# Order of work in a fused attention and mixture-of-experts kernel: rough scores one tile less ahead, loads of biases further ahead

### What does this kernel compute?

```python
sa, ca, ga, sb, cb, gb = modulation(silu(c) @ wmod)         # per sequence
h = layernorm(x) * (1 + ca) + sa                            # 512 x 128
q, k, v = h @ Wq, h @ Wk, h @ Wv                            # 16 heads of 64
w = softmax(q k^T + position_bias)                          # bias by bucket of the distance
x = x + ga * ((w v) @ Wo)
h = layernorm(x) * (1 + cb) + sb
x = x + gb * (top-1 of 2 experts(h) + shared expert(h))     # hidden size 512
```

### Which lines change?

Five things move; no instruction is added or removed.

- `rough_scores(it + 2, 1)` and its `tops` leave the end of an iteration (and the part ahead of the loop) for the start of the next one.
- Within an iteration, the first projection stands between scores 0 and 1, scores 2 and 3 follow each other, the second half of `attend(it - 1, 1)` follows the first score of head 1, and the turning of the context moves from before score 2 to after score 3 of head 1. VectorE and ScalarE follow this order.
- The DMA queue loads the biases of a pair one iteration sooner; the rows of maxima come first in an iteration.
- GpSimd makes the low part of FFN weight block 1 an iteration sooner.
- At the last pair, the matmul that spreads the gates follows the first two half scores, and VectorE gates the output weights after two bands.

```diff
             spread(1)
+            biases_in(sp, 1)
             load_pair(4)
             for it in range(PAIRS):
                 if it < LAST:
-                    biases_in(sp, it + 1)
+                    max_rows_in(it + 1)
+                if it + 2 < PAIRS:
+                    biases_in(sp, it + 2)
+                    spread(it + 2)
                 if it + 5 < PAIRS:
                     load_pair(it + 5)
-                if it < LAST:
-                    max_rows_in(it + 1)
-                if it + 2 < PAIRS:
-                    spread(it + 2)
...
                 if it == LAST - 2:
                     ffn_weights_lo(0)
+                    ffn_weights_lo(1)
                 if it == LAST - 1:
-                    ffn_weights_lo(1)
                     ffn_weights_lo(2)
...
-                exponentials(it, 0, (0, 1))
+                exponentials(it, 0, (0,))
                 if project:
                     pair_hi_part(it + 2, 0)
+                exponentials(it, 0, (1,))
...
+                exponentials(it, 1, (2, 3))
                 context_out(it - 1)
-                exponentials(it, 1, (2, 3))
...
-            tops(2, 1)
             v_lo_part(2)
             for it in range(1, LAST - 1):
                 scaled_context(it - 1, 0)
                 if it == 3:
                     gates_from_mod()
+                tops(it + 1, 1)
                 band(it, 0, 0)
+                pair_lo_part(it + 2, 0)
                 band(it, 0, 1)
                 tops(it + 1, 2)
-                pair_lo_part(it + 2, 0)
                 band(it, 0, 2)
+                band(it, 0, 3)
                 tops(it + 1, 3)
-                band(it, 0, 3)
                 pair_lo_part(it + 2, 1)
...
                 band(it, 1, 3)
-                tops(it + 2, 1)
...
+            last_band(0, 0, 0)
+            last_band(0, 0, 1)
             gate_out_weights()
-            for kt in (0, 1, 2):
-                last_band(0, 0, kt)
+            last_band(0, 0, 2)
...
             scores(0, 1, 2)
-            rough_scores(2, 1)
             scores(0, 1, 3)
...
                 more = it + 2 < PAIRS
+                rough_scores(it + 1, 1)
                 scores(it, 0, 0)
+                if more:
+                    project(it + 2, 0)
                 scores(it, 0, 1)
                 if it >= 2:
                     out_product(it - 2)
                 rough_scores(it + 1, 2)
-                if more:
-                    project(it + 2, 0)
                 scores(it, 0, 2)
+                scores(it, 0, 3)
                 attend(it - 1, 1, FRONT)
-                scores(it, 0, 3)
                 rough_scores(it + 1, 3)
                 if more:
                     project(it + 2, 1)
+                scores(it, 1, 0)
                 attend(it - 1, 1, BACK)
-                scores(it, 1, 0)
                 turn_tops(it + 1)
                 scores(it, 1, 1)
                 if more:
+                    project(it + 2, 2)
                     rough_scores(it + 2, 0)
-                if more:
-                    project(it + 2, 2)
-                turn_context(it - 1)
                 scores(it, 1, 2)
                 attend(it, 0, FRONT)
                 scores(it, 1, 3)
-                if more:
-                    rough_scores(it + 2, 1)
+                turn_context(it - 1)
                 attend(it, 0, BACK)

+            last_scores(0, 0, 0)
+            last_scores(0, 0, 1)
             pe.wait_ge(diag_done, 3)
             pe.wait_ge(ctx_out, LAST - 1)
             pe.matmul(TURN[:, 0:3 * P], ones[:, :], gate_diag[:, :], start=True, stop=True).then_inc(spread_gate, 1)
-
-            last_scores(0, 0, 0)
-            last_scores(0, 0, 1)
             out_product(LAST - 2)
```

More of the change, by code:

```diff
@@ L1120, in _ @@
                 band(it, 1, 3)
-                tops(it + 2, 1)
             n = LAST - 1
             scaled_context(n - 1, 0)
+            tops(LAST, 1)
             band(n, 0, 0)
@@ L1128, in _ @@
             band(n, 0, 2)
+            band(n, 0, 3)
             tops(LAST, 3)
-            band(n, 0, 3)
             scaled_context(n - 1, 1)
```

### What did one profiled run look like?

How to read it: one execution, slowest core, us unless ns; L and a number is a source line. 1 busy time by engine, 2 the same in 40 slices (tenths; PEclk the granted TensorE clock), 3 DMA queues, 4 the chain that set the end, 5 groups by cost and what they waited for, 6 DMA issues and landing times.

```text
span 139.4 us, 4128 instructions; the slowest of 8 cores (137.7 to 139.4 us)
## 1 busy us (share of the span) xinstructions
PE 129.7 (93%) x1480; PEld 79.4 (57%) x1480; DVE 111.3 (80%) x256; ACT 86.6 (62%) x268; POOL 88.9 (64%) x116
## 2 busy tenths in 40 slices
PE   6998987979999999999999999999979989999990
PEld 2253342437466547356546654754748768799990
DVE  0847976997989998998998999898466478887772
ACT  4226365875766768477666865896837563677750
POOL 1416025797589869588968976997999964053110
PEclk9999999999999999999999999999999999999999
DMA  4994799977754785793692388289200000000011
GB/s 110 240 192 136 194 165 209 220 153 168 98 120 110 154 140 113 173 134 52 135 221 41 83 163 152 51 186 203 38 0 5 5 0 0 5 2 2 7 38 38
DMA packets 11925, 14.82 MB, mean 106 GB/s; under 512 B 1472, under 2 KB 8032, under 8 KB 11904
## 3 DMA queue, kind: packets, MB, share of 16 engines
q1 hardware_dynamic: 11616, 14.33, 50.5%
q10 hardware_dynamic: 288, 0.23, 0.8%
HBM read 7.69 MB, written 0.55 MB: 59 GB/s over the span
## 4 chain that ended last, share of the span: by engine, by line
PE 72%; DVE 10%; DMA 6%; ACT 4%; issue 3%; SPq 1%; POOL 1%; DVEq 0%; ACTq 0%; POOLq 0%
PE twin L1388 7%; PE twin L1399 7%; PE twin L1254 5%; PE twin L1432 5%; PE twin L1433 4%; PE twin L1434 4%; PE twin L1370 4%; DMA exp_bias<-bias_scratch 4%; PE twin L1504 2%; PE twin L1299 2%; PE twin L1707 2%; PE twin L1498 2%; DMA far_scratch<-far_stage 2%; PE twin L1682 2%; PE twin L1704 2%
## 5 line engine op out<-in xcount | busy, mean ns | idle before, releaser
L584 POOL TENSOR_TENSOR probs_lo<-probs 128x512 f16<-128x512 f32 x55 | 56.8, 1047 | 15.6 <-DVE probs L1022 14.1
L1012 DVE TENSOR_REDUCE row_max<-twin 128x2 f32<-128x1024 f32 x28 | 34.0, 1218 | 1.0 <-PE twin L1370 1.0
L733 ACT ACTIVATE probs<-twin 128x294 f32<-128x294 f32 (+2 forms) x84 | 22.6, 308 | 13.9 <-PE twin L1399 13.7
L1022 DVE TENSOR_TENSOR probs<-twin,exp_bias 128x218 f32<-128x218 f32 (+1 forms) x56 | 23.5, 427 | 7.0 <-ACT twin L735 5.8
L1432 PE MATMUL twin<-v_hi,probs 128*128 128x65 f16 x224 | 23.1, 194 | 0.0
L1433 PE MATMUL twin<-v_lo,probs 128*128 128x64 f16 x224 | 23.1, 193 | 0.0
L1434 PE MATMUL twin<-v_hi,probs_lo 128*128 128x65 f16 x224 | 23.0, 193 | 0.0
L1432 PEld LDWEIGHTS twin<-v_hi,probs 128*128 128x128 bf16 x224 | 20.6, 97 | 4.0 <-issue 1.8
L1388 PE MATMUL twin<-op_a 128*128 128x512 f16 x56 | 21.2, 379 | 1.7 <-DVE probs L1022 1.0
L735 ACT ACTIVATE twin<-twin 128x218 f32<-128x218 f32 (+1 forms) x56 | 22.1, 395 | 0.0
L1433 PEld LDWEIGHTS twin<-v_lo,probs 128*128 128x128 bf16 x224 | 20.5, 99 | 2.2
(11 more groups left out here) (177 smaller groups left out, 312.5 us busy)
## 6 DMA issues: line engine op xcount, KB each, us to landing
op_a<-parts SPq DMA_DIRECT2D x32, 128.0 KB, 2.5
w_raw<-in_w SPq DMA_DIRECT2D x13, 256.0 KB, 4.4
exp_bias<-bias_scratch SPq DMA_DIRECT2D x8, 308.0 KB, 5.7
op_b<-parts SPq DMA_DIRECT2D x16, 128.0 KB, 2.4
x<-in_x SPq DMA_DIRECT2D x1, 256.0 KB, 3.2
w_raw<-in_w SPq DMA_DIRECT2D x2, 128.0 KB, 5.3
op_b<-const_keyrows SPq DMA_DIRECT2D x1, 256.0 KB, 7.4
wmod<-in_wmod SPq DMA_DIRECT2D x1, 256.0 KB, 6.9
```

What stands on the lines that cost most here:

```text
L584: pool.tensor_tensor(probs_lo[:, o:o + S], probs[:, o:o + S], probs[:, o:o + S].bitcast(BF16)[:, 1:2 * S:2], ALU.subtract).then_inc(lo_poo ...
L733: outside = act.activation(probs[:, o + a:o + b], st_bank(kt)[:, a:b], ACT.Exp)
L1012: dve.reduce_max(row_max[:, t:t + TPB + 1:TPB], s_twin(n, t)[:, :].rearrange("p (h c) -> p h c", c=S), AXX).then_inc(top_done, 2)
L1022: dve.tensor_tensor(probs[:, o + q0:o + q1], st_bank(kt)[:, q0:q1], exp_bias[:, g2 - c0:g2 - c0 - (q1 - q0):-1], ALU.mult).then_inc(band_d ...
```

### What were the times without the change?

| | |
|---|---|
| time, median of 3 (lowest to highest) | 141.97 us (141.0 to 142.3) |
| the profiled execution's own time | 141.19 us |
| its span, slowest core (all cores) | 139.4 us (137.7 to 139.4) |
| granted TensorE clock, all cores | 1.00 |
| TensorE matmul busy | 129.7 us, 93% |
| VectorE busy | 111.3 us, 80% |
| ScalarE busy | 86.6 us, 62% |
| GpSimd busy | 88.9 us, 64% |

### What was predicted before the run?

TensorE, busy 10.00 of every 10 us between 60 and 80 us, was taken as the bound. Terms -0.3 - 0.6 + 0.4 + 0.2 gave -0.3 us, taken as -0.5 us: 141.5 us, range 140.2 to 142.8.

### Did it help?

Change in run time: +1.3%.

The changed kernel takes 142.46 us (median of 20 runs, 141.87 to 144.51) against 140.86 us (20 runs, 139.81 to 142.30) for the kernel before: 1.34% slower, ratio 1.0134 with a 95% interval of 1.0115 to 1.0154, or about 1.9 us; the two medians lie 1.60 us apart. Medians take in every run, ratios only the runs outside the chip's slower state, in which the cores of a die show a lower clock and a longer time. The profiled executions have spans of 141.4 and 139.4 us, so the traces hold 2.0 us to be found.

What follows compares the result with a forecast made beforehand.

Steps and rivals of the forecast that it cites:

- The maxima at the entry: Loop entry: maxima of tile 1 of pair 2, moved into iteration 1 before the first band, delay TensorE by 0.4 us.
- The projection ahead of score 1: Iteration 1: given no cost; the projection was only said to wait for V at 34.27 plus 0.69 us.
- Gate arithmetic and maxima in a row in iteration 3: Iteration 3: both precede the first band, which already ended a wait at 58.88 us; costs 0.2 us more.
- The steady iterations: Loop with TensorE fully busy: the new order wins only slivers, 0.3 us over all iterations.
- the way to a slower kernel: Loop: maxima of 1.22 us ahead of two bands cost 0.3 us in each of six iterations, 143.5 us; slower by over 1%: 0.15.
- A further 0.2 us for VectorE relieved by earlier bands: VectorE: earlier bands may relieve it further, so the sum of -0.3 us was taken as -0.5 us.
- The last pair: Loop end: gate matmul falls into the wait, bands start about 0.4 us sooner; together 0.6 us saved.
- The DMA order: DMA queue: the moves touch no wait that ends last, as no load holds TensorE after the first bands; no gain.

### Why was the prediction wrong?

The prediction said 141.5 us, 0.5 us under the 141.97 us then known, 63% for a change within 1% and 15% for slower by over 1%. It came out 1.34% slower (142.46 against 140.86 us), on the wrong side of no change. That 142.46 us still falls between the 140.2 and 142.8 named is luck: the forecast was reckoned from 141.97 us, the median of 3 runs, 1.1 us above the median of 20. The main cause is the entry of the loop: from the last score of pair 0 to the first score of iteration 2 the changed kernel takes 15.41 us against 13.76, and 1.65 of the 2.0 us between the two traces stand there. Two moves make it: the maxima of tile 1 of pair 2 left an idle stretch of VectorE for the busy one ahead of the first band, and the first projection, which must wait for VectorE, went ahead of score 1. With the rough scores and maxima of this tile ahead of the loop again and this projection behind score 1 again, nothing else undone, the entry takes 13.79 us and the kernel runs at 1.0001 times the kernel before (0.9968 to 1.0034).

Term by term:

- **The maxima at the entry, forecast at 0.4 us.** The mechanism was seen, the maxima of 1.22 us leaving an idle stretch of VectorE for the place ahead of the first band; the size was wrong. With tile 1 of every pair moved alone in the kernel before, the entry costs 1.12 us more, as score 2 waits 1.10 us for its band. The forecast set most of their length against the wait of the projection for the low part of V. That wait does not cover them: VectorE starts the maxima only after that low part and the normalisation, at 35.20 us, when TensorE's wait for the low part is over (34.80 us).
- **The projection ahead of score 1: no term in the sum.** This is the step that failed first of all. The forecast named the projection's wait for the low part of V, but as cover for the maxima; what the projection's new place does to score 1 behind it was put at nothing. In iteration 1 the projection cannot start before VectorE has read the low part of V from its PSUM bank, done at 34.74 us (34.05 + 0.69). The kernel before issues scores 0 and 1 and the rough scores of tile 2 into that wait. The change puts the projection ahead of score 1, so score 1 starts 4.80 us after the last score of pair 0 instead of 3.00 (35.45 against 33.87 us); its exponentials come after the projection's high part on ScalarE, and its band, which releases score 3, is late too. With tile 1 wholly at its old places this order alone keeps the entry at 15.11 us, 1.35 more than before. The two costs overlap: in the changed kernel, putting back the first tile alone won only 0.3 us.
- **Gate arithmetic and maxima in a row in iteration 3, forecast at 0.2 us.** It was 0.77 us (12.76 against 11.99). With the gate arithmetic moved into VectorE's idle time ahead of the loop, the iteration takes 11.49 us and the ratio falls from 1.0134 to 1.0056. The kernel before already lost 0.51 us here (11.99 against 11.48). The forecast looked at the first band, and that starts only 0.26 us later in the iteration; but the rough scores of tile 2 now wait for the maxima of tile 1, 0.61 us, and score 3 waits another 0.39 us for its band, where the kernel before has one wait of 0.33 us. In the change the first gate operation also ran into GpSimd: 0.66 us in place of 0.16, ending with GpSimd's operation. It does so on all 8 cores, and on none of a kernel with tile 1 at its old places. Whether its 0.50 us make up most of the 0.77 was not tried apart.
- **The steady iterations, forecast to win 0.3 us.** They won nothing: 11.48 us in iterations 2, 4 and 5 of both kernels. TensorE was busy all of 11.48 us in both. The forecast of a loss of 0.3 us in each of six iterations, named as the way to a slower kernel (maxima ahead of the bands that release the adjacent scores 2 and 3), did not happen either: it put the slower outcome in the wrong place.
- **A further 0.2 us for VectorE relieved by earlier bands.** Nothing shows it: VectorE is busy for 114.0 us in the changed kernel against 111.3 before, and no steady iteration is shorter.
- **The last pair, forecast to win 0.6 us.** The mechanism is there: with the gate matmul behind the first two half scores, the third half score starts 11.98 us after the first score of iteration 6 (105.24 less 93.26), where it took 12.40 before (103.46 less 91.06), so 0.42 us are won. Yet to the end the slowest core wins 0.20 us (48.14 against 48.34 us). The difference lies at one operation of VectorE, the low part of the last pair's fourth tile (256 columns). In the changed kernel it lasts 1.24 us on four cores, beginning 0.08 us after a GpSimd operation on the slowest, and these take 48.10 to 48.16 us from iteration 6 to the end; on the other four it lasts 0.42 or 0.43 us, and they take 47.46 to 47.53 us. In the kernel before it lasts 0.89 us on every core, and they take 48.17 to 48.44. So against the mean of the kernel before, 48.33 us, the changed kernel wins 0.8 us in this stretch where VectorE's operation comes first, and about 0.2 us where GpSimd's does, as on the slowest core.
- **The DMA order, forecast at nothing.** This held in so far as the order carries no loss. With tile 1 of every pair at its old places and the first projection of iteration 1 behind score 1, the rest of the change kept, the new DMA order and the sooner weight block on GpSimd among it, the kernel takes 139.90 us, 0.9940 of the kernel before (0.9917 to 0.9963).

The sum was also built the wrong way for such a change. At the entry it took one wait of TensorE and asked what the moved work does to it; what had to be asked is which work stood in that wait before, and whether all of it still stands there.

### What carries over to other kernels?

The first iteration of a software pipeline meets waits that the steady ones do not have. When the loop's order is laid anew, go through its first iteration by itself: list the operations that filled each wait, and look at whether the new order still has them ahead of the waiting one. Two small moves can cost nearly the same time, so undoing one shows little (here 0.3 us of 1.65); undo them together before ruling either out. A one-time piece of work in an iteration is priced by what stands next to it, as the gate arithmetic was here, and it is best put where the engine idles already (iteration 3 then fell from 12.76 to 11.49 us, and the entry grew by 0.13).

### What did the runs show of the hardware?

A VectorE operation that begins shortly after a GpSimd operation can last until that one ends. At the last pair, in the changed kernel (timelines of VectorE and of GpSimd):

```profile
107.19 1.24 DVE L1153 TENSOR_TENSOR op_b<-op_b 128x256 f16<-128x256 f32 x1 [0.80 <-ACT op_b L840]
```
```profile
107.11 1.04 POOL L598 TENSOR_TENSOR w_lo<-w_raw 128x512 f16<-128x512 f32 x1
```

GpSimd's operation ends at 108.15 us, VectorE's at 108.43. With tile 1 of every pair at its old places, VectorE comes first and GpSimd pays instead (1.25 us for the operation that took 1.04):

```profile
106.46 0.43 DVE L1153 TENSOR_TENSOR op_b<-op_b 128x256 f16<-128x256 f32 x1 [0.64 <-ACT op_b L840]
```
```profile
106.53 1.25 POOL L598 TENSOR_TENSOR w_lo<-w_raw 128x512 f16<-128x512 f32 x1
```

So a shift of 0.15 us between two engines changed one operation by 0.81 us. The changed kernel alone shows both: four of its cores have 1.24 us there, four 0.42 or 0.43. The Trainium skill says of this, in "SBUF — State Buffer", section "Who interferes with whom", that a VectorE operation with two inputs in SBUF and a GpSimd operation that reads SBUF exclude each other, and that "Issue order, not op shape, decides who blocks." The trace agrees: 1.24 against 0.43 us for VectorE, 1.04 against 1.25 us for GpSimd. The gate operation in iteration 3, with a single input, lasted 0.66 us against 0.16 and ended with GpSimd's operation (58.55 and 58.53 us). The same section names `tensor_scalar`, the kind of this operation, among those that can enter a mode with two ports and then contend with GpSimd; the trace agrees.
